# Seven quarter products for keys and values from sequence 1 on, sign weights in rings with a DRAM copy

### Which function is being tuned?

```python
xn = layernorm(X)                                  # X: (8, 512, 512)
# attention, with its own layernorm (gamma, beta)
Q, K, V = split(layernorm(xn) * gamma + beta) @ W_in + b_in
K, V = rotary(K, 256), rotary(V, 256)
A = 0.5 * sum_rows(K / |K| * V / |V|) + 0.5
att = (A[:, None, :] * Q) @ W_out + b_out + xn
# feed-forward, hidden width 2048
h = relu(xn @ sign(up).T * up_scale)
ffn = h @ sign(down).T * down_scale * output_scale
out = xn + att + ffn
```

### What was edited?

From sequence 1 on, the input and the weights of keys and values are cut into quarters (two halves of the rows or columns, two halves of the features). The 512 x 1024 product becomes seven products of quarters with sums taken beforehand (`S1` to `S4` of the input for each sequence, `T1` to `T4` of the weights once in sequence 0). The partial products are added in PSUM or by VectorE. Sequence 0 keeps the plain product. To make room, the signs of both weights live in rings of four chunks. Sequence 0 writes every chunk of signs to a DRAM scratch tensor, and each chunk is read back ahead of its use in every later sequence. The loads of raw weights, the copies and the loads of `w_out` are put into a new order on SyncE's queue.

```diff
-        up_sign = sb("up_sign", [P, H, K, P], F32R)
-        down_sign = sb("down_sign", [P, H, D], F32R)
+        up_ring = sb("up_ring", [P, RING, K, P], F32R)
+        down_ring = sb("down_ring", [P, RING, D], F32R)
+        sz_hi = sb("sz_hi", [P, 4, 2, SEQ // 2], F32R)
+        sz_lo = sb("sz_lo", [P, 4, 2, SEQ // 2], F32R)
+        sign_store = nc.dram_tensor("sign_store", (2, H, P, D), F32, kind="Internal").ap()
...
# SyncE
+            def keep_up(c):
+                sp.wait_ge(up_signed, c + 1)
+                sp.dma_start(sign_store[0, c], up_ring[:, c % RING].rearrange("p k h -> p (k h)").bitcast(F32)
+                             ).then_inc(up_kept[c % RING], 16)
...
+            def next_up(b, c):
+
+                sp.wait_ge(up_mm, b * H + (c + 1))
+                s = c % RING
+                sp.dma_start(up_ring[:, s].rearrange("p k h -> p (k h)").bitcast(F32), sign_store[0, (c + RING) % H]
+                             ).then_inc(up_in[s], 16)
...
-            for n in range(SIGN_SLOTS):
-                sign_piece(n)
-            for n in range(SIGN_SLOTS, 2 * H):
-                sign_piece(n)
-                if 6 * K <= n and n % 2 == 0:
-                    late_piece(K + (n - 6 * K) // 2)
-                if n == 5 * K:
+            for c in range(RING):
+                up_raw(c)
+            down_raw(0)
+            keep_up(0)
+            down_raw(1)
+            keep_up(1)
+            for c in range(RING, H):
+                up_raw(c)
+                if c >= 2 * RING and c < 3 * RING:
+                    late_piece(K + (c - 2 * RING))
+                if c - 2 < KEEP:
+                    keep_up(c - 2)
+                down_raw(c - 2)
+                if c - 4 < RING:
+                    keep_down(c - 4)
+                if c == 2 * RING:
                     load_rows(0)
+            down_raw(H - 2)
+            down_raw(H - 1)
...
+                    for c in range(RING, 2 * RING):
+                        keep_down(c)
+                    spread_scales()
+                    for c in range(2 * RING, KEEP):
+                        keep_down(c)
+                    for c in range(KEEP, H):
+                        keep_up(c)
                     sp.wait_ge(up_signed, H)
-                    sp.wait_ge(down_signed, H)
-                    load_cols()
-                    spread_scales()
+                    for k in range(K):
+                        if k:
+                            sp.wait_ge(down_signed, KEEP + k + 1)
+                        sp.dma_start(xz[:, k, :], x_cols[1, k]).then_inc(x1_in[k], 16)
+                        keep_down(KEEP + k)
...
# ScalarE, sequence 0
-                    if first and c + AHEAD < H:
-                        sign_up(c + AHEAD)
-                        sign_down(c + AHEAD)
+                    if first and c + RING < H:
+                        sign_up(c + RING)
+                    if first and c + 2 < H:
+                        sign_down(c + 2)
+                    if first and 4 <= c < 8:
+                        weights_hi(0, c - 4)
+                    if first and c >= 12:
+                        weights_hi(1, c - 12)
...
# VectorE, keys and values from sequence 1 on: out = bank + other
+                plus(b, P1A, 0, t0, 0, bk)
+                plus(b, P2A, D1A, kvb[:, 0, 0, :], 1, t0)
+                plus(b, P5A, 0, t1, 2, bv)
+                plus(b, P6A, 0, t2, 0, bv)
+                plus(b, P1B, D2A, t0, 3, bk)
+                plus(b, P3A, D4A, kvb[:, 0, 1, :], 2, t2)
+                products(base, b, 0, 0)
+                plus(b, P7A, D3A, kvb[:, 1, 1, :], 0, t1)
+                accumulate(base, b, 0)
...
# TensorE
+            def product(bank, left, slot, fresh):
+
+                for k in range(2):
+                    l_hi, l_lo = left(k)
+                    hi, lo = win_hi[:, slot, k, :], win_lo[:, slot, k, :]
+                    mm(banks[bank][:], l_hi, hi, start=(fresh and k == 0), stop=False, skip_group_check=True)
+                    mm(banks[bank][:], l_lo, hi, start=False, stop=False, skip_group_check=True)
+                    last = mm(banks[bank][:], l_hi, lo, start=False, stop=(k == 1), skip_group_check=True)
+                last.then_inc(kv_mm, 1)
...
+                product(x0, quarter(0, 0, 0), K_TOP, True)
+                product(z, quarter(0, 1, 0), K_LOW, True)
+                product(w, summed_quarter(S1, 0), T1, True)
+                pe.wait_ge(kv_biased, kv_done(b, D1A))
+                product(x0, summed_quarter(S2, 0), T2, False)
+                product(x1, quarter(0, 0, 1), K_TOP, True)
+                pe.wait_ge(kv_biased, kv_done(b, D3A))
+                product(w, summed_quarter(S4, 0), V_LOW, False)
+                pe.wait_ge(kv_biased, kv_done(b, D4A))
+                product(x0, summed_quarter(S3, 0), T3, False)
+                pe.wait_ge(kv_biased, kv_done(b, D2A))
+                product(z, quarter(0, 1, 1), K_LOW, True)
+                pe.wait_ge(kv_biased, kv_done(b, D6A))
+                product(x0, quarter(1, 1, 0), T4, False)
...
```

More of the change, by code:

```diff
@@ L116, in attention_ffn_kernel, with quarters, w_slot, w_hi @@
         v_raw = [kb, vb, acc_p[:].rearrange("p a i -> p (a i)"), acc_r[:].rearrange("p a i -> p (a i)")]
+        sums = [kvb[:, 1, 0, :], kvb[:, 1, 1, :], part[:], prod[:, 0:4, :].rearrange("p a i -> p (a i)")]
+        def quarters(tile):
+            return tile.rearrange("p (k s) -> p k s", k=2)
+        def w_slot(j, k):
+            slot = (K_TOP, V_TOP, Q_AT)[j] if k < 2 else (K_LOW, V_LOW, Q_AT + 1)[j]
+            return slot, k % 2
+        def w_hi(j, k):
+            slot, half = w_slot(j, k)
+            return win_hi[:, slot, half, :]
+        def w_lo(j, k):
+            slot, half = w_slot(j, k)
+            return win_lo[:, slot, half, :]
+        def first_down(c):
+            if c < RING or c >= KEEP:
+                return down_ring[:, c % RING, :]
+            tile = sz_hi if c < 2 * RING else sz_lo
+            return tile[:, c % RING].rearrange("p k s -> p (k s)")
+        def up_piece(c):
+            return c if c < RING else 2 * c - 2
+        def down_piece(c):
+            return RING + c if c < 2 else 2 * c + 3 if c < 14 else c + H
+        def kv_done(b, n):
+            return b * 14 + (n - 6)
         beta_prod = dscale_bc[:]
@@ L131, in attention_ffn_kernel @@
         x0_in = [sem(f"x0_in{r}") for r in range(R)]
+        x1_in = [sem(f"x1_in{k}") for k in range(K)]
         x_in = sem("x_in")
@@ L139, in attention_ffn_kernel @@
         sign_in = [sem(f"sign_in{i}") for i in range(SIGN_SLOTS)]
+        up_in = [sem(f"up_in{i}") for i in range(RING)]
+        down_in = [sem(f"down_in{i}") for i in range(RING)]
+        up_kept = [sem(f"up_kept{i}") for i in range(RING)]
+        first_down_kept = sem("first_down_kept")
+        sz_down_kept = sem("sz_down_kept")
+        last_down_kept = sem("last_down_kept")
         out_dma = sem("out_dma")
@@ new lines, in sequence @@
+                    sp.wait_ge(wout_set, K)
+                    sp.dma_start(res[:], x[b].rearrange("(r p) d -> p r d", p=P)).then_inc(res_in, 16)
+                    for c in range(KEEP, H):
+                        sp.wait_ge(up_kept[c % RING], 16 * (H // RING))
+                        next_up(b, c)
+                    sp.wait_ge(last_down_kept, 16 * RING)
+                    for c in range(KEEP, H):
+                        next_down(b, c)
+                else:
+                    if not last:
+                        sp.wait_ge(zt_set, b * K + K)
+                        sp.wait_ge(s_set, b * 4)
+                        load_cols()
+                    sp.wait_ge(out_dma, b * (16 * R))
+                    sp.dma_start(res[:], x[b].rearrange("(r p) d -> p r d", p=P)).then_inc(res_in, 16)
+                    for c in range(H + DOWN_LAG):
+                        if c < (KEEP if last else H):
+                            next_up(b, c)
+                        if DOWN_LAG <= c < (KEEP if last else H) + DOWN_LAG:
+                            next_down(b, c - DOWN_LAG)
+                        if c == 4 and not last:
+                            load_rows(b)
+                        if c == 10 and not last:
+                            store_scales()
+                        if c == 11 and not last:
+                            spread_scales()
@@ L334, in sum_beta, with turn @@
                     nc.gpsimd.tensor_tensor(beta_sum[part], beta_sum[part], beta_prod, ALU.add).then_inc(beta_summed, 1)
[L336 to L346, removed]
+            def turn(b, n, first):
+                if first:
+                    pool.wait_ge(kv_biased, 2 * n + 2)
+                else:
+                    pool.wait_ge(kv_biased, kv_done(b, max(ROW_KEYS[n], ROW_VALUES[n])))
+                if n:
+                    pool.wait_ge(turned_set, b * R + n)
+                slot, row = (0, n) if first else (n % 2, ROWS[n])
```

(178 more changed lines are left out.)

234 lines of the change are left out of this document (166 added, 68 removed).

### What does the profiler show before the change?

One profiled execution on the slowest core, in us unless ns is written; L12 is line 12 of the kernel. 1 busy time (PEld: TensorE's weight loads), 2 busy tenths in 40 slices (PEclk: granted clock), 3 DMA queues, 4 the chain that ended last, 5 costly groups with the idle time before them and its releaser, 6 DMA issues.

```text
span 842.5 us, 10973 instructions
## 1 busy us (share of the span) xinstructions
PE 831.6 (99%) x3682; PEld 685.7 (81%) x3682; DVE 509.2 (60%) x990; ACT 302.1 (36%) x563; POOL 116.3 (14%) x142
## 2 busy tenths in 40 slices
PE   6999999999999999999999999999999999999998
PEld 3888888888888888888888888888888888888886
DVE  7865856557475574846648466475664656555323
ACT  3674233333343332333313333143332433324322
POOL 5368003000040001300012000220002100031000
PEclk9999999999999999999999999999999999999999
DMA  8557112100301004010040100410003100110001
GB/s 278 168 170 252 37 67 84 51 25 1 116 33 50 25 0 149 0 50 25 0 149 14 36 25 0 149 49 26 0 25 124 50 25 0 38 63 1 1 1 50
DMA packets 27524, 50.70 MB, mean 60 GB/s; under 512 B 3952, under 2 KB 4080, under 8 KB 27504
## 3 DMA queue, kind: packets, MB, share of 16 engines
q1 hardware_dynamic: 27504, 50.45, 17.6%
HBM read 42.02 MB, written 8.42 MB: 60 GB/s over the span
## 4 chain that ended last, share of the span: by engine, by line
PE 97%; POOL 1%; DMA 1%; SPq 0%; issue 0%; DVE 0%; POOLq 0%
PE bank L866 14%; PE bank L867 14%; PE bank L877 14%; PE bank L878 14%; PE bank L802 14%; PE bank L804 14%; PE bank L803 14%; PE bank L886 1%; DMA kvb<-in_w_in 1%; POOL full L334 1%; POOL dscale_bc L333 0%; PE bank L822 0%; SPq L205 0%; POOL full L329 0%; SPq L194 0%
## 5 line engine op out<-in xcount | busy, mean ns | idle before, releaser
L866 PE MATMUL bank<-zt_hi,up_sign 128*128 128x512 f32 x512 | 200.2, 391 | 0.0
L867 PE MATMUL bank<-zt_lo,up_sign 128*128 128x512 f32 x512 | 199.3, 389 | 0.0
L877 PE MATMUL bank<-down_sign,hid_hi 128*128 128x512 f32 x512 | 199.2, 389 | 0.0
L878 PE MATMUL bank<-down_sign,hid_lo 128*128 128x512 f32 x512 | 199.2, 389 | 0.0
L431 ACT ACTIVATE full<-bank,uscale_c 128x512 f32<-128x512 f32 x128 | 88.2, 689 | 244.4 <-PE bank L867 243.3
L646 DVE TENSOR_TENSOR hid_lo<-full,hid_hi 128x512 fp32r<-128x512 f32 x128 | 89.8, 707 | 136.8 <-ACT hid_hi L432 136.8
L877 PEld LDWEIGHTS bank<-down_sign,hid_hi 128*128 128x128 f32 x512 | 96.1, 188 | 20.1
L878 PEld LDWEIGHTS bank<-down_sign,hid_lo 128*128 128x128 f32 x512 | 96.1, 188 | 20.0
L866 PEld LDWEIGHTS bank<-zt_hi,up_sign 128*128 128x128 f32 x512 | 96.2, 188 | 19.8
L867 PEld LDWEIGHTS bank<-zt_lo,up_sign 128*128 128x128 f32 x512 | 96.1, 188 | 19.8
L802 PE MATMUL bank<-win_hi,zt_hi 128*128 128x512 f32 x256 | 101.5, 397 | 0.7 <-DVE win_lo L577 0.7
(11 more groups left out here) (116 smaller groups left out, 1027.9 us busy)
## 6 DMA issues: line engine op xcount, KB each, us to landing
res<-in_x SPq DMA_DIRECT2D x8, 1024.0 KB, 6.9
out<-res SPq DMA_DIRECT2D x32, 256.0 KB, 2.0
xz<-in_x_cols SPq DMA_DIRECT2D x7, 1024.0 KB, 5.5
xz<-in_up SPq DMA_DIRECT2D x16, 256.0 KB, 3.0
xz<-in_down SPq DMA_DIRECT2D x16, 256.0 KB, 3.2
kvb<-in_x SPq DMA_DIRECT2D x14, 256.0 KB, 2.7
kvb<-row_scales SPq DMA_DIRECT2D x7, 512.0 KB, 3.4
res<-in_w_in SPq DMA_DIRECT2D x8, 256.0 KB, 5.6
```

The lines of the kernel that those rows point to most:

```text
L866: mm(bank[:], up_sign[:, c, k, :], zt_hi[:, k, :], start=(k == 0), stop=False)
L867: last = mm(bank[:], up_sign[:, c, k, :], zt_lo[:, k, :], start=False, stop=(k == K - 1))
L877: mm(banks[r][:], hid_hi[:, c % HID_SLOTS, s], down_sign[:, c, :], start=(c == 0), stop=False)
L878: last = mm(banks[r][:], hid_lo[:, c % HID_SLOTS, s], down_sign[:, c, :], start=False, stop=(c == H - 1))
```

### What were the times without the change?

| | before |
|---|---|
| median of 3 executions | 842.96 us (842.71 to 844.37) |
| the profiled execution's own time | 844.36 us |
| its span | 842.5 us |
| granted TensorE clock, mean | 0.998 of full speed |
| PE busy | 831.6 us (99%), 3,682 records |
| DVE / ACT / POOL busy | 509.2 / 302.1 / 116.3 us |
| DMA | 50.70 MB, 60 GB/s over the span |

### What happened to the run time?

Run time went up by 0.81%.

| | before | after |
|---|---|---|
| median | 843.10 us (842.71 to 844.37, 4 executions) | 849.88 us (849.06 to 851.86, 4 executions) |
| ratio to before | | 1.0081, 95% interval 1.0061 to 1.0102 |
| the profiled execution's own time | 844.36 us | 849.68 us |
| its span | 842.5 us | 847.9 us |
| sequence 1's first matmul starts at | 121.7 us | 145.5 us |

What follows compares the result with a forecast made beforehand. The prediction took TensorE, 99% busy, to bound the kernel. Its terms summed as 843 - 19 + 1.5 + 5 + 2.5 = 833 us; it predicted 832 us, between 825 and 839.

Steps and rivals of the forecast that it cites:

- The saving: Keys and values in seven sequences: from 96 matmuls to 84, at 0.227 us a matmul, 19 us less.
- The holes forecast for the seven-product stage: Some products wait for VectorE's addition of the product before last into SBUF: 0.2 us lost a sequence, 1.5 us in all.
- The strongest case for a slower kernel: VectorE misses each of some ten waits by 0.25 us: seven sequences lose 17 us, with sequence 0's 7.5 us 848 us.
- The first hole on the queue: Sequence 0: `w_out` load, waiting for GpSimd's split, delays raw down chunk 6 and hidden chunk 5; TensorE loses 5 us.
- The second hole: Copies to DRAM crowd SyncE's queue ahead of the next input; VectorE's waits there may cost 2.5 us more.

### Why was the prediction wrong?

**The main cause.** The change was slower because of the order of SyncE's queue in sequence 0. With the `w_out` loads moved back to up chunks 12 to 15, and the loads of sequence 1's input and of the residual rows put ahead of the last 16 copies to DRAM, the same operations and the same bytes took 833.19 us: 0.9882 of the time before, where the change as it was made took 1.0081. Sequence 1 then starts at 129.2 us in place of 145.5, which is 16.3 of the 23.8 us that sequence 0 had lost.

Sequence 0 falls into two stretches, divided by the row sums of its attention. The table has them in us, read from the profiled execution of each kernel; the moves are added one by one. The time ahead of the first up projection differs from execution to execution (38.5 to 39.8 us in kernels that have the same work there), so the stretches are the safer comparison.

| kernel | first up projection starts at | from there to the row sums | from the row sums to sequence 1 |
|---|---|---|---|
| before | 40.0 | 37.4 | 44.3 |
| the change as it was made | 39.0 | 50.1 | 56.4 |
| `w_out` loads moved back | 39.8 | 39.4 | 58.1 |
| and sequence 1's input ahead of the copies | 39.6 | 39.4 | 51.7 |
| and the residual rows ahead of the copies: all three moves | 39.7 | 39.5 | 50.1 |
| all three, weight sums on 8 columns | 38.5 | 37.4 | 50.3 |
| all three, GpSimd's sums of the input held back | 38.7 | 39.5 | 49.4 |

By the stretches the order of the queue has 17.0 of 24.8 us: 10.7 in the first and 6.3 in the second.

**The saving was forecast rightly.** The prediction counted 84 matmuls fewer at 0.227 us, 19 us, by the distance of their starts and not by the 0.39 us of a record. From the start of sequence 1 to the end the kernel took 702.4 us in place of 720.8, 18.4 less.

**The holes forecast for the seven-product stage hardly came.** The prediction gave 0.2 us a sequence to products that wait for VectorE. PE shows no wait at all after 150 us. A sequence takes 99.87 us in the mean, against 102.50 before: 2.63 us less, where twelve matmuls at 0.227 us make 2.72. The missing 0.1 us is about half of what the prediction allowed. The strongest case for a slower kernel, ten such waits missed in every sequence, had no part in it: the kernel is slower, but by sequence 0, and that this case's 848 us lie close to the measured 849.88 is chance.

**The first hole on the queue was seen, and under-sized.** The prediction had this chain link by link: the `w_out` load ahead of raw down chunk 6, its wait for GpSimd's split, the sign ahead of the relu, the hidden chunk that comes late. It gave 5 us to it. The idle time was 8.0 us, and with the `w_out` loads alone moved back the row sums came 9.9 us earlier (10.7 counted from the first up projection). Three things were missed: GpSimd's split ended at 63.6 us where it had ended at 62.4 before; the raw chunk took 4.9 us to land, not 3; and TensorE came back from the idle time at 1.2 GHz, at 0.43 us a matmul for nine of them, 1.8 us more.

**The second hole was named, and mis-sized most.** The prediction gave 2.5 us to the copies that crowd the queue ahead of the next input. From the row sums of sequence 0 to the start of sequence 1 the kernel took 56.4 us, against 44.3 before: 12.1 us more. VectorE waited 9.7 us for the input. With the input alone ahead of the copies the kernel took 845.08 us, 4.8 less than as it was made, and VectorE then waited 5.8 us for the residual rows behind the same copies. Putting these ahead too brought only 1.7 us more in this stretch. With all three loads moved it took 50.1 us, so the queue had about 6 of the 12.1.

**What the queue does not explain.** With all three moves sequence 1 still starts 7.5 us later than before, and the prediction's sum had no term for engine work in sequence 0. About 2 us are shown: VectorE's 16 passes for the weight sums on 8 columns in place of 512 bring the stretch up to the row sums back to the 37.4 us of the kernel before (the whole kernel took 830.37 us in place of 833.19). The other 5.8 us, between the row sums and sequence 1, stay open. GpSimd's sums of the input run beside VectorE's residual passes there and slow four of them by about 1 us each, but holding GpSimd back until two evictions were done (831.68 us) made that stretch only 0.6 us shorter, since the slowing moved to the passes behind. With the weight sums whole VectorE is busy nearly all the time there; with the sums on 8 columns it waits 3.2 us for the input, which stands behind the spread of the row scales on the queue. This suggests that VectorE's work and the transfers both stand close to the limit there, which no run tested by taking both away.

**The step that failed** is thus the pricing of sequence 0, 5 us for the chain behind the `w_out` load and 2.5 us for the copies ahead of the next input. The runs showed 10.7 us for the first, and for the second a stretch that grew by 12.1 us, 6.3 of them by the order of the queue. The weight sums, 2.1 us, had no term. With a start that happened to be 1.1 us shorter, sequence 0 lost 23.8 us where 7.5 were forecast, and that outweighs the 18.4 us saved.

### What carries over to other kernels?

When a change saves a little in every round and pays once ahead of the first, add up the one-time stage as carefully as the rounds: here 18.4 us were saved in seven rounds and 23.8 paid in one. On a queue that issues in order, go through every transfer that someone waits for and ask what stands ahead of it, waits as well as plain copies; copies that nobody needs soon belong behind all of them. If one load is moved ahead and the gain is less than expected, look for the next load behind the same copies, and then for the work of the engine that waited. When two traces are compared, measure from an event that the edit can't touch: here 1.2 us of a difference of 3.1 lay ahead of it.

### What did the runs show of the hardware that was not expected?

- After 8.0 us without a matmul, with weights and moving data at hand again, TensorE ran nine matmuls at a granted clock of about 0.50, 1.2 GHz, before it came back to 0.23 us each. The Trainium skill names these two levels on the page "TensorE: Matmul & The Clock Gate", section "What's actually happening"; the spacing of 0.43 and 0.23 us here agrees.
- VectorE and GpSimd slow each other where both work in SBUF: 0.69 us became 1.66 for a pass over two tensors, 0.54 became 1.51 for one over a tensor and two scalars of a row, and GpSimd's first sum of the input took 1.52 us in sequence 0 of the change as made and 1.29 in the later sequences. The Trainium skill, page "GPSIMD Engine Reference", section "Specifications", states that the two share their SBUF interfaces, with contention for VectorE instructions that have two SBUF inputs or run in a two-port mode. The pass over two tensors agrees; whether the other ran in such a mode no run here shows.
- Reading 256 KB chunks back from DRAM all through the later sequences, 137 GB/s in sequence 1, cost TensorE nothing that shows: it has no wait after 150 us. In sequence 0, at 290 GB/s between 60 and 112 us, raw chunks took 3.9 us from issue to landing in the median, against 3.0 (up) and 3.2 (down) for all raw chunks of the kernel before.
